# A 48-step recurrence: its input added on TensorE by an identity matmul, in place of an addition on VectorE

## What was changed

The addition on VectorE, its buffer `rin` and its semaphore `carried` go. For each of the 48 steps TensorE now first multiplies `u_st` by the identity into `pR` and then accumulates the product with `at_blk` onto it; ScalarE takes the tanh straight from `pR` in PSUM. The first step (j = 0), which read `u_st` directly, now also goes through the identity matmul. VectorE no longer waits for `u_evac` ahead of the pass. The wait for the last state stands ahead of both matmuls.

```diff
-        rin = [sb(f"r_in{n}", [P, NCH]) for n in range(2)]
-        carried = sem("r_carried")
@@ vector
-                def step(t, slot):
-                    for j, n, l in steps_at(t, slot):
-                        if j:
-                            if j >= 2:
-                                dve.wait_ge(state, j - 1)
-                            first = 1 if l == 0 else 0
-                            if first:
-                                dve.tensor_copy(rin[j % 2][:, 0:1], v.u_st[:, l, 0:1])
-                            dve.wait_ge(carried, j)
-                            dve.tensor_tensor(rin[j % 2][:, first:NCH], pR[j % 2][:, first:NCH], v.u_st[:, l, first:NCH],
-                                              ALU.add).then_inc(summed, 1)
-
                 dve.wait_ge(t_done, NT)
-                dve.wait_ge(u_evac, NT)
...
-                    step(t, 0)
                     if t:
                         finish(t - 1)
-                    step(t, 1)
                     if t + 1 < NT:
                         if t:
                             dve.wait_ge(x_done, t)
                         normalise(t + 1)
-                        step(t, 2)
                         units(t + 1)
-                        step(t, 3)
@@ scalar
                 def step(t, slot):
                     for j, n, l in steps_at(t, slot):
-                        src = rin[j % 2][:, :]
-                        if j:
-                            act.wait_ge(summed, j)
-                        else:
-                            act.wait_ge(u_evac, NT)
-                            src = v.u_st[:, 0, :]
+                        act.wait_ge(summed, j + 1)
                         if j == SWEEPS * L - 1:
                             act.wait_ge(saved, 1)
-                        act.activation(v.h_st[:, l, :], src, ACT.Tanh, bias=v.u_bias[:, 0:1]).then_inc(state, 1)
+                        act.activation(v.h_st[:, l, :], pR[j % 2], ACT.Tanh, bias=v.u_bias[:, 0:1]).then_inc(state, 1)
@@ tensor
                     for j, n, l in steps_at(t, slot):
                         if j:
                             pe.wait_ge(state, j)
-                            if l:
-                                ins = pe.matmul(pR[j % 2], v.at_blk, v.h_st[:, l - 1, :], start=True, stop=True)
-                            else:
-                                ins = pe.matmul(pR[j % 2][:, 1:NCH], v.at_blk, v.h_st[:, L - 1, 0:NCH - 1],
-                                                start=True, stop=True)
-                            ins.then_inc(carried, 1)
+                        ins = pe.matmul(pR[j % 2], ident, v.u_st[:, l, :], start=True, stop=(j == 0),
+                                        skip_group_check=True)
+                        if l:
+                            ins = pe.matmul(pR[j % 2], v.at_blk, v.h_st[:, l - 1, :], start=False, stop=True,
+                                            skip_group_check=True)
+                        elif n:
+                            ins = pe.matmul(pR[j % 2][:, 1:NCH], v.at_blk, v.h_st[:, L - 1, 0:NCH - 1],
+                                            start=False, stop=True, skip_group_check=True)
+                        ins.then_inc(summed, 1)
```

## What the kernel has to compute

```python
x = L0_attn_x
xn = _layernorm(x)                      # then once more inside the layer, with ln_w, ln_b
u = einsum('bsd,nd->bsn', xn, Ws) + bs + einsum('bsd,nd->bsn', xn, Wi) + bi
def step(h, u_t):
    h = tanh(h @ A.T + u_t)
    return (h, h)
_, H = scan(step, h0, swapaxes(u, 0, 1))          # 2048 steps, 4 sequences
out = einsum('bsn,dn->bsd', H, Wo) + bo
gate = sigmoid(einsum('bsd,ed->bse', xn, Wg) + bg)
s = out * gate + residual
g = silu(L0_ffn(xn))                    # 64 hidden units, each an inner net of 16
x = x + s * g
...                                     # second layer: attention and experts
```

## Baseline

| | before |
|---|---|
| median of 3 runs | 1440.54 us |
| lowest, highest | 1438.91, 1441.86 us |
| the profiled execution: time, span | 1441.86, 1440.0 us |
| TensorE matmuls busy (PE) | 1188.2 us, 83% |
| VectorE busy (DVE) | 1024.4 us, 71% |
| ScalarE busy (ACT) | 641.3 us, 45% |
| mean granted TensorE clock | 0.924 of full speed |

### Its profile

One profiled execution on the slowest core, in us unless ns is written; L12 is line 12 of the kernel. 1 busy time (PEld: TensorE's weight loads), 2 busy tenths in 40 slices (PEclk: granted clock), 3 DMA queues, 4 the chain that ended last, 5 costly groups with the idle time before them and its releaser, 6 DMA issues. The chain is left out here.

```text
span 1440.0 us, 23105 instructions
## 1 busy us (share of the span) xinstructions
PE 1188.2 (83%) x7455; PEld 798.5 (55%) x7455; DVE 1024.4 (71%) x1974; ACT 641.3 (45%) x981; POOL 626.7 (44%) x530
## 2 busy tenths in 40 slices
PE   4899999588888885245999989999899999999910
PEld 3566665366666664033676666666656666666600
DVE  7677777578888888695667667676676765776638
ACT  4855565234444432004445445445454454553522
POOL 6500000147777776112554545545446445464430
PEclk9999999699999998557999999999999999999955
DMA  9250000000000010104655546555455555555569
GB/s 325 96 199 1 1 0 1 30 16 30 30 30 30 30 30 17 58 15 100 113 107 99 82 93 105 108 104 74 99 98 111 107 68 116 89 111 104 67 164 340
DMA packets 165462, 122.41 MB, mean 85 GB/s; under 512 B 88528, under 2 KB 158032, under 8 KB 165232
## 3 DMA queue, kind: packets, MB, share of 16 engines
q1 hardware_dynamic: 131424, 83.90, 20.4%
q0 software_dynamic: 25200, 35.85, 17.0%
q10 hardware_dynamic: 8736, 1.33, 0.5%
HBM read 58.91 MB, written 44.30 MB: 72 GB/s over the span
## 5 line engine op out<-in xcount | busy, mean ns | idle before, releaser
L1742 ACT ACTIVATE e_h_all<-e_pH,e_b1c,e_h_scale 128x512 f32<-128x512 f32 x256 | 199.4, 779 | 284.5 <-PE e_pH L1783 271.0
L1797 PE MATMUL e_pY<-e_w_hi,e_h_hi 128*128 128x256 f16 x1024 | 279.6, 273 | 16.7 <-DVE e_w_lo L1617 10.1
L1526 POOL DMA_INDIRECT e_xg<-xn_rows,e_icol x140 | 162.5, 1161 | 290.4 <-DVE e_icol L1558 257.5
L1798 PE MATMUL e_pY<-e_w_lo,e_h_hi 128*128 128x256 f16 x1024 | 279.1, 273 | 0.0
L1799 PE MATMUL e_pY<-e_w_hi,e_h_lo 128*128 128x256 f16 x1024 | 279.1, 273 | 0.0
L1541 POOL DMA_INDIRECT expert_sums<-e_yo,e_dcol x128 | 214.5, 1676 | 71.6 <-issue 46.5
L1660 DVE TENSOR_TENSOR e_h_lo<-e_h_all,e_h_hi 128x512 f16<-128x512 f32 x256 | 177.6, 694 | 71.5 <-ACT e_h_hi L1742 65.7
L1781 PE MATMUL e_pH<-e_xT,e_w_hi 128*128 128x512 f16 x512 | 197.4, 385 | 21.8 <-DMA e_xT<-e_xs 21.8
L1782 PE MATMUL e_pH<-e_xT,e_w_hi 128*128 128x512 f16 x512 | 197.1, 385 | 0.0
L1783 PE MATMUL e_pH<-e_xT,e_w_lo 128*128 128x512 f16 x512 | 197.0, 385 | 0.0
L1797 PEld LDWEIGHTS e_pY<-e_w_hi,e_h_hi 128*128 128x128 f16 x1024 | 100.1, 98 | 42.4 <-DVE e_h_lo L1660 24.5
(11 more groups left out here) (246 smaller groups left out, 2174.1 us busy)
## 6 DMA issues: line engine op xcount, KB each, us to landing
raw<-expert_w SPq DMA_DIRECT2D x18, 1024.0 KB
expert_sums<-a_zero SPq DMA_DIRECT2D x10, 1024.0 KB, 11.3
x_st<-x SPq DMA_DIRECT2D x16, 512.0 KB, 9.1
xn_rows<-c_xn SPq DMA_DIRECT2D x16, 512.0 KB, 3.0
f_ya<-expert_sums SPq DMA_DIRECT2D x16, 512.0 KB, 6.8
out<-f_ya SPq DMA_DIRECT2D x16, 512.0 KB, 5.6
e_xg<-xn_rows,e_icol POOLq DMA_INDIRECT x140
e_xT<-e_xs SPq DMA_TRANSPOSE x136
```

Of the source, the lines that this page charges most:

```text
L1526: pool.indirect_dma_start(xg[:, q, 0:D + E], None, v.xn3_dram, bass.IndirectOffsetOnAxis(icol[u][:, q:q + 1], axis=0), bounds_check=N - 1, ...
L1742: last = act.activation(dst, pH[h % NPH][:, :], ACT.Relu, bias=b1c[eu][:, h:h + 1], scale=h_scale[eu][:, 0:1])
L1797: pe.matmul(pY[:, q, :], h_hi[:, h, cols], w2_hi[:, h, :], start=(h == 0), stop=False)
L1798: pe.matmul(pY[:, q, :], h_hi[:, h, cols], w2_lo[:, h, :], start=False, stop=False)
```

## A guess before measuring

The prediction took TensorE to bound the second pass: 48 added matmuls cost 10.6 us, the vanished stall gives 3.3 us back, and the sum of +7.3 us carries unchanged to the end, giving 1447.8 us, range 1443.0 to 1456.0.

## Measured

Slower: a run takes 0.54% more time than it did.

The kernel took 1448.38 us (median of 7 runs, 1444.0 to 1450.97) against 1440.33 us for the kernel before in the same comparison (7 runs, 1436.31 to 1441.86). The ratio is 1.0054, with a 95% interval of 1.0038 to 1.007: 8.05 us slower. The profiled execution has a span of 1448.0 us, against 1440.0 us.

A forecast was written before the change was run, and what follows sets the result against it.

The forecast's parts named there:

- Less work on VectorE buys nothing: Second pass: taking 47 additions and two short copies from VectorE, which is not the bound, alone buys nothing.
- The price of a matmul, 0.22 us: Second pass, TensorE: a step's matmul takes the array 0.22 us, so 48 added ones cost 10.6 us.
- No cost of the further weight loads: Second pass, TensorE: the +7.3 us sum charges nothing for the additional weight loads.
- dearer case of +12 us: Second pass, TensorE: if each additional weight load shows by 0.1 us, the change costs +12 us.
- The stall gives about 3.3 us back: Third step of a tile: VectorE leaves the round trip, the stall vanishes, 11 x 0.3 = 3.3 us back.
- The sum: Second pass: 10.6 us of added matmuls less 3.3 us of stall, +7.3 us carried unchanged to the end.
- strongest way to no slowdown: Third step: the 0.94 us wait is nearly all real loss; removing it eleven times pays for 10.6 us, giving 1440.8 us.

## Review

### Why the prediction was right, and what it credited wrongly

The measured outcome is 8.05 us slower (ratio 1.0054, 1.0038 to 1.007), and the forecast was 7.3 us slower. The main cause: the change moved the addition of u from an engine with idle time to the one that sets the pace. In a window of the second pass TensorE was busy for 23.85 of 24.00 us; 48 more matmuls on it, four in each of the first twelve tiles, made a tile with steps take 12.89 us instead of 12.31, and the pass end 7.21 us later. That shift was still 7.2 us at the first expert matmul and 7.4 us at the last one.

**Less work on VectorE buys nothing: right.** VectorE's busy time fell from 17.51 to 16.07 us in a window of 24 us, and its wait for the gate's matmuls rose from 3.10 to 3.96 us a tile. A kernel that kept every addition on VectorE and in the round trip, and only had 47 identity matmuls added on TensorE, had the changed kernel's period, 12.89 us, to the hundredth.

**The price of a matmul, 0.22 us: right.** A tile without steps takes 11.11 us. With TensorE free of stalls, one matmul in each of the four steps gives 12.00 us, two give 12.89, three gave 13.79: 0.89, 0.89 and 0.90 us for each four, or 0.2225 us for one. The 48 added ones are 10.7 us. The price was readable ahead of the change, from the start of one 128x128 float32 matmul to that of the next where neither waits. The Trainium skill, in "TensorE: Matmul & The Clock Gate", section "Wait — 56ns, not 53.3ns?", gives 55.6 ns from start to start for a warm matmul of 128 columns. Four times that, an estimate from this figure, is 0.222 us, and the 0.2225 us here agree, at the granted clock of 1.00 (2.4 GHz). The factor of four is one that the traces show with 512 columns: two bf16 matmuls took 0.43 us together in the kernel before (123.00 to 123.43), two float32 ones 1.72 us in the kernel with the added matmuls and VectorE kept (123.53 to 125.25).

**No cost of the further weight loads: right to leave out.** The forecast's dearer case of +12 us wanted 0.1 us for each added load. In the changed kernel's timeline the load for the second matmul starts at 123.50, while the first matmul runs from 123.28 to 123.77, and the matmuls start at 123.61 and 123.83, 0.22 us apart. The Trainium skill, in "TensorE: Matmul & The Clock Gate", in the table at its head, says that TensorE's queue pulls weight loads ahead of matmuls in flight; the trace agrees at this place.

**The stall gives about 3.3 us back: the size was right, the credit was the step that failed.** Before the change TensorE had no matmul to run for about 0.32 us at the third step of a tile. The forecast charged the added matmuls in full and booked the end of this stall to VectorE alone, which leaves the chain from matmul to addition to tanh and back, so that the tanh no longer queues behind VectorE's 1.22 us operation.

The queueing was real. With only one addition of VectorE moved ahead of that operation, the period of a tile fell from 12.31 to 12.00 us, and the pass ended 3.55 us earlier. Before, the addition started at 121.89, when the operation was through, and the tanh behind it ended at 122.62, when TensorE had run out of work. Taking VectorE out of the chain without adding the matmuls gave 12.00 us too.

But the separate credit was wrong. With the matmuls added and VectorE left in the chain, full price and kept stall would have given a period of 13.19 us; it was 12.89 us, the changed kernel's own. By the third step of a tile the two added matmuls of the first two steps have made TensorE 0.44 us later against VectorE (the matmul rows in front of that step start 4.46 us behind the tile's gate eviction for 4.02, VectorE's addition 5.23 us in both), more than the stall of 0.32 us. Tile 0, in which no such operation of VectorE stands ahead of the second step, had no stall to fill and paid the full 0.89 us for its four matmuls (11.78 to 12.67). So either half of the change hides the stall, and beside the added matmuls VectorE's leaving the chain was worth nothing. Both accounts give the same sum for this change, so on this point the right total was luck: it could not tell them apart.

**The sum.** 48 x 0.2225 = 10.7 us, less 3.55 us of stall, is 7.1 us; the pass began 0.07 us later, and 7.21 us were measured at its last tile. The forecast's strongest way to no slowdown took the 0.94 us that the weight loader waited at the third step as nearly all lost; TensorE's matmuls lost 0.32 us there, since 0.94 counts time in which earlier matmuls still ran.

**What stays open.** The remaining 0.8 us of the profiled difference arise behind the pass, 0.2 us in the experts and 0.5 us in the final combination. It is not shown that the change causes them: the expert stage took between 700.7 and 704.4 us in four kernels on one chip that differ only ahead of it, with no order of what was added. In the totals such differences stand beside the effect: the kernel with the moved addition was 3.98 us faster on the median, with an interval that just reaches zero.

### What to carry to other kernels

Moving work to a busy engine costs its full start-to-start time there, less only the idle time that it fills; read that idle time from the period of the loop with and without the work, not from the wait in a weight loader's row. When an engine waits in a dependent chain, first look at what stands in front of the chain's small operation on the other engine: moving one 0.29 us addition ahead of one 1.22 us operation took the stall away, and nothing in the pass became longer for it. And when one change does two things, each may hide the same stall, so their gains do not add; try each alone before giving one of them the credit.

### What the runs showed of the hardware

A tanh of 128x128 float32 read from PSUM took 0.368 us (median of 48), the same from SBUF 0.402 us (median of 47).

The granted clock in the attention stage, whose work is the same in all kernels, did not fall at the same place each time. A value between 0.50 (1.2 GHz) and 1.00 (2.4 GHz) is a mean over a stretch with both. The windows of the kernel before, and then of the one with the moved addition, each from 40.1 us behind the first copy of the stage:

```profile
302.00:322.00 20.00, 16.26 (x85) 11.82 (x84) 13.57 (x23) 8.32 (x13) 11.68 (x9) 0.91 0.09 27
```

```profile
298.40:318.40 20.00, 15.06 (x96) 11.54 (x99) 15.16 (x24) 9.76 (x17) 12.93 (x11) 1.00 0.09 27
```

Windows from one copy of the tanh states to the next, for the same three stretches, of the kernel before and then of the one with the moved addition:

```profile
276.42:306.23 29.81, 25.52 (x119) 19.64 (x119) 13.36 (x29) 10.07 (x15) 4.92 (x8) 0.90 0.05 18
306.23:324.75 18.52, 16.21 (x83) 11.77 (x83) 14.52 (x24) 6.93 (x14) 13.02 (x11) 0.91 0.09 30
324.75:343.12 18.37, 14.62 (x83) 11.26 (x83) 14.83 (x24) 8.33 (x16) 13.07 (x11) 1.00 0.09 30
```

```profile
272.85:301.03 28.18, 23.89 (x119) 18.51 (x119) 13.36 (x29) 9.95 (x16) 4.92 (x8) 0.95 0.05 19
301.03:317.95 16.92, 14.62 (x83) 11.27 (x83) 15.16 (x24) 6.91 (x13) 12.48 (x11) 1.00 0.11 32
317.95:336.32 18.37, 14.62 (x83) 11.26 (x83) 14.84 (x24) 8.34 (x15) 13.64 (x12) 1.00 0.10 30
```

In the first stretch the clock was 0.90 and 0.95, in the second 0.91 and 1.00. The stretches were 1.63 and 1.60 us shorter at the higher clock, and TensorE's busy time in them fell by 1.63 and 1.59 us. The third took 18.37 us at 1.00 in both, so a full clock alone does not make a stretch as short as 16.92 us. The stage, from its first copy to the first expert matmul, took 400.8 us before and after the change, 400.3 and 400.5 us with one and two added matmuls and VectorE kept, and 397.7 and 397.3 us in the two kernels whose second pass ended earlier. What sets where the clock falls was not tried, and each of these times is of one execution. They show that a gain of 3 us ahead of this stage can come with another 3 us that are not its own.
